# Layer normalisation of pairs of tiles inside the third layer's edge sum, and four result buffers in the last experts

## The edit

The edge sum of the third layer gets `norm=True`: after the two residuals of a pair, VectorE takes the pair's statistics and moments, GpSimd the power, and VectorE writes the two normalised tiles. VectorE's loop is unrolled for this (for the same stage in either form), and TensorE gets twelve matmuls of constants behind its last sum. The router's projection of that layer is called with `normed_in=True` and leaves its own statistics, power and normalisation out. The results and the indices of the last experts get four buffers instead of two, each with its own semaphore.

```diff
+def keep_running(nc, K, bank, n):
+    for _ in range(n):
+        nc.tensor.matmul(K.PS[:, bank, 0:P], K.IDENT[:], K.ONES[:], start=True, stop=True)
...
 def norm_project_stage(...)
-                variance(0)
+                if not normed_in:
+                    variance(0)
                 for c in range(len(chunks)):
-                    if c + 1 < len(chunks):
+                    if c + 1 < len(chunks) and not normed_in:
                         variance(c + 1)
-                    norm(c)
+                    if not normed_in:
+                        norm(c)
...
-                for c, (t0, k) in enumerate(chunks):
+                for c, (t0, k) in enumerate(chunks if not normed_in else ()):
...
-                    pe.wait_ge(normed, c + 1)
+                    if not normed_in:
+                        pe.wait_ge(normed, c + 1)
+                    elif c == 0 and row is not None:
+                        pe.wait_ge(dve, 1)
...
 def edge_sum_stage(...)
+            @block.gpsimd
+            def _(pool):
+                if norm:
+                    with pool.Fori(0, T // 2) as t:
+                        pool.wait_ge(var_ready, t + 1)
+                        nc.gpsimd.tensor_tensor(M[:, 5, :], M[:, 4, :], K.NEG_HALF[:, 0:2], ALU.pow).then_inc(rstd_ready, 1)
...
                         last.then_inc(summed, 1)
+                if norm:
+                    keep_running(nc, K, 7, 12)
...
-                with v.Fori(0, T // 2) as t:
+                for t in range(T // 2):
                     for q in range(2):
                         v.wait_ge(summed, 2 * t + q + 3)
                         v.wait_ge(sum_free, 2 * t + q + 2)
-                        finish(v, link, 2 * t + q, K.PS[:, q, 0:n], 2 * links * t, sum_free, TMP)
-                link.skip(2 * links * (T // 2 - 1))
+                        finish(v, link, 2 * t + q, K.PS[:, q, 0:n], 0, sum_free, TMP)
+                    if norm:
+                        v.wait_ge(sum_free, 2 * t + 4)
+                        for a in range(2):
+                            last = nc.vector.bn_stats(ST[:, a, :], K.X[:, bass.ds(2 * t + a, 1), :].rearrange("p a d -> p (a d)"))
+                        link(last)
+                        nc.vector.tensor_tensor(M[:, 0, :], ST[:, :, 1], ST[:, :, 4], ALU.add)
+                        nc.vector.tensor_tensor(M[:, 1, :], ST[:, :, 1], ST[:, :, 4], ALU.subtract)
+                        link(nc.vector.tensor_tensor(M[:, 2, :], ST[:, :, 2], ST[:, :, 5], ALU.add))
+                        nc.vector.tensor_scalar(M[:, 0, :], M[:, 0, :], 0.5, None, ALU.mult)
+                        link(nc.vector.tensor_tensor(M[:, 3, :], M[:, 1, :], M[:, 1, :], ALU.mult))
+                        link(nc.vector.scalar_tensor_tensor(M[:, 2, :], M[:, 3, :], P / 4.0, M[:, 2, :], ALU.mult, ALU.add))
+                        nc.vector.tensor_scalar(M[:, 4, :], M[:, 2, :], 1.0 / P, LN_EPS, ALU.mult, ALU.add).then_inc(var_ready, 1)
+                        v.wait_ge(rstd_ready, t + 1)
+                        for a in range(2):
+                            tile = bass.ds(2 * t + a, 1)
+                            last = nc.vector.tensor_scalar(K.XN[:, tile, :].rearrange("p a d -> p (a d)"),
+                                                           K.X[:, tile, :].rearrange("p a d -> p (a d)"),
+                                                           M[:, 0, a:a + 1], M[:, 5, a:a + 1], ALU.subtract, ALU.mult)
+                        link(last)
...
 def layer2_gnn(...)
         edge_sum_stage(nc, K, "a2", lambda j: XS[:, j, :], 3 * C, finish, 3,
-                       bufs=lambda sb: (sb("sum", [P, C], F32), sb("s", [P, 2], F32)))
+                       bufs=lambda sb: (sb("sum", [P, C], F32), sb("s", [P, 2], F32)), norm=True)
...
 def moe32_layer(...)
-        norm_project_stage(nc, K, "f2p", K.R[:, 16:48], E, 4, lambda t, k: LG[:, t:t + k, :], bias=K.BR[:, 16:48], loads=loads)
+        norm_project_stage(nc, K, "f2p", K.R[:, 16:48], E, 4, lambda t, k: LG[:, t:t + k, :], bias=K.BR[:, 16:48], loads=loads,
+                           normed_in=True)
...
 def capacity_experts_stage(...)
-        Y = sb("results", [R, 2, B, P], F32)
-        TO = sb("to", [R, 2, B], I32)
+        YRING = 4
+        Y = sb("results", [R, YRING, B, P], F32)
+        TO = sb("to", [R, YRING, B], I32)
...
-                    q, x = e % 2, XE[:, e % XRING]
-                    if e >= 2:
-                        v.wait_ge(stored[q], 16 * B * (e // 2))
+                    q, x = e % YRING, XE[:, e % XRING]
+                    if e >= YRING:
+                        v.wait_ge(stored[q], 16 * B * (e // YRING))
```

More of the change, by code:

```diff
@@ L220, in norm_project_stage @@
 def norm_project_stage(nc, K, name, W, n, per, dest, bias=None, twice=False, affine=False, row=None,
-                       loads=(), arrival=None, fill=None, rows_in=None):
+                       loads=(), arrival=None, fill=None, rows_in=None, normed_in=False):
     ctx, sb, sem = open_stage(nc, name)
@@ L512, in edge_sum_stage @@
 def edge_sum_stage(nc, K, name, moving, n, finish, links, bufs=None, adj=None, landing=None, ahead=None,
-                   store=None):
+                   store=None, norm=False):
     ctx, sb, sem = open_stage(nc, name)
@@ L533, in edge_sum_stage @@
         passed, stored = sem("passed"), sem("stored")
+        var_ready, rstd_ready = sem("var_ready"), sem("rstd_ready")
+        ST, M = (sb("stats", [P, 2, 6], F32), sb("moments", [P, 6, 2], F32)) if norm else (None, None)
         with nc.Block(no_gpsimd_drain=True) as block:
+            @block.gpsimd
[4 more added lines that the diff above has]
+                        nc.gpsimd.tensor_tensor(M[:, 5, :], M[:, 4, :], K.NEG_HALF[:, 0:2], ALU.pow).then_inc(rstd_ready, 1)
             @block.sync
@@ L2608, in capacity_experts_stage @@
         summed, freed, y_ready, dve, values = sem("summed"), sem("freed"), sem("y_ready"), sem("dve"), sem("values")
-        stored, in_first = [sem("stored0"), sem("stored1")], sem("in_first")
+        stored, in_first = [sem(f"stored{q}") for q in range(YRING)], sem("in_first")
         slots = D["slots3"]
@@ L2624, in _ @@
                 for e in range(E):
-                    q = e % 2
+                    q = e % YRING
                     if e < E - 1:
@@ L2633, in _ @@
                             .then_inc(stored[q], 16)
-                for q in range(2):
-                    pool.wait_ge(stored[q], 16 * B * E // 2)
+                for q in range(YRING):
+                    pool.wait_ge(stored[q], 16 * B * E // YRING)
             @block.sync
```

## The program it belongs to

```python
def _layernorm(x, axis=-1, eps=1e-05):
    m = jnp.mean(x, axis=axis, keepdims=True)
    v = jnp.var(x, axis=axis, keepdims=True)
    return (x - m) / jnp.sqrt(v + eps)

def _L2_gnn_ref(X, A, W_fc, b_fc, w_att, b_att):
    H = X @ W_fc + b_fc
    scores = (H @ w_att[:d])[:, None] + (H @ w_att[d:])[None, :] + b_att
    alpha = jax.nn.softmax(jnp.where(A > 0, scores, -1e9), axis=1)
    return alpha @ H

def _L2_ffn_ref(x, router_w, router_b, W1, b1, W2, b2):     # 32 experts, one for each node
    idx = jnp.argmax(x @ router_w.T + router_b, axis=-1)
    h = jax.nn.relu(jnp.einsum('nd,ndh->nh', x, W1[idx]) + b1[idx])
    return jax.nn.relu(jnp.einsum('nh,nhd->nd', h, W2[idx]) + b2[idx])
...
x = x + _L2_gnn_ref(_layernorm(x), adj, ...)
x = x + _L2_ffn_ref(_layernorm(x)[None], ...)[0]
x = x + _L3_gnn_ref(_layernorm(x), adj, ...)
x = x + _L3_ffn_ref(_layernorm(x)[None], ...)[0]            # 8 experts with a capacity
```

## Where the time went without the edit

| | before |
|---|---|
| median of three runs | 2064.57 us |
| profiled execution's own time | 2063.99 us |
| its span | 2062.2 us |
| mean granted TensorE clock | 0.908 |
| busy TensorE matmul / weight load | 1675.9 us (81%) / 1316.7 us (64%) |
| busy VectorE / ScalarE / GpSimd | 1353.9 us (66%) / 963.8 us (47%) / 414.5 us (20%) |

### Its profile

The page is one execution under the profiler, slowest core; times in us unless marked ns, Lnnn a source line. Parts: engine busy times, 40 slices in busy tenths (PEclk is TensorE's granted clock), DMA queues, the critical chain, the costliest instruction groups (busy, mean ns, idle before and its releaser), DMA issues. The chain is left out here.

```text
span 2062.2 us, 32389 instructions
## 1 busy us (share of the span) xinstructions
PE 1675.9 (81%) x10527; PEld 1316.7 (64%) x10528; DVE 1353.9 (66%) x3358; ACT 963.8 (47%) x1124; POOL 414.5 (20%) x439
## 2 busy tenths in 40 slices
PE   4499788888983798669999967993798897799676
PEld 2255455555552686569999966882455676799665
DVE  4754899999998435565666664456424546678747
ACT  1433899999992253433333323331432343665322
POOL 1000000000000347112333345662001001002335
PEclk9699999999996599879999988997897898899888
DMA  4886422222271126740000005652000000400142
GB/s 155 349 319 226 90 60 60 60 60 60 60 129 41 50 70 170 211 130 1 11 10 10 15 17 166 194 179 66 0 0 23 0 0 0 113 12 32 50 112 69
DMA packets 156147, 174.28 MB, mean 85 GB/s; under 512 B 71864, under 2 KB 135426, under 8 KB 151960
## 3 DMA queue, kind: packets, MB, share of 16 engines
q1 hardware_dynamic: 141679, 136.91, 23.1%
q0 software_dynamic: 13808, 33.86, 5.1%
q10 hardware_dynamic: 576, 2.52, 0.3%
HBM read 125.00 MB, written 50.91 MB: 85 GB/s over the span
## 5 line engine op out<-in xcount | busy, mean ns | idle before, releaser
L718 ACT ACTIVATE head_loop_step<-head_loop_scores,head_loop_bigd 128x1664 fp8e4<-128x1664 f32 x232 | 371.0, 1671 | 18.4 <-DVE head_loop_masked L741 16.7
L783 PE MATMUL psum<-head_loop_masked,head_loop_parts 128*102 128x512 fp8e4 (+1 forms) x1664 | 329.4, 350 | 52.4 <-DVE head_loop_masked L741 50.9
L783 PEld LDWEIGHTS psum<-head_loop_masked,head_loop_parts 128*102 128x102 bf16 x1664 | 185.1, 130 | 192.7 <-issue 97.8
L741 DVE TENSOR_TENSOR head_loop_masked<-head_loop_step,edge 128x416 uint32<-128x416 uint32 x416 | 224.7, 584 | 2.2 <-ACT head_loop_step L718 1.9
L760 DVE TENSOR_SCALAR head_loop_step<-head_loop_scores,head_loop_negd 128x1664 uint8<-128x1664 f32 x184 | 198.7, 1080 | 4.4 <-DMA head_loop_scores<-head_scores 4.4
L1192 ACT ACTIVATE cosine_probs<-psum 128x512 f32<-128x512 f32 x169 | 101.0, 598 | 207.8 <-PE psum L1353 206.6
L1376 PEld LDWEIGHTS psum<-g_x,cosine_masked 128*128 128x128 f32 x1352 | 174.2, 191 | 11.6 <-DVE cosine_masked L1226 3.8
L1376 PE MATMUL psum<-g_x,cosine_masked 128*128 128x129 f32 x1352 | 180.3, 276 | 0.2
L1353 PE MATMUL psum<-normed_t,g_qt 128*128 (+1 forms) x684 | 177.3, 383 | 3.8 <-DVEq L1219 3.8
L1226 DVE SCALAR_TENSOR_TENSOR cosine_masked<-edge,cosine_probs 128x512 f32<-128x512 f32 (+1 forms) x169 | 121.5, 719 | 80.0 <-ACT cosine_probs L1192 41.3
L1778 PE MATMUL psum<-g_hp,weighted_weights 128*128 128x129 f32 x1352 | 159.0, 278 | 5.8 <-DVE weighted_weights L1718 5.6
(11 more groups left out here) (438 smaller groups left out, 2798.9 us busy)
## 6 DMA issues: line engine op xcount, KB each, us to landing
edge<-in_adj SPq DMA_DIRECT2D x14, 1664.0 KB, 9.6
expert_slots<-zero SPq DMA_DIRECT2D x1, 14784.0 KB, 54.2
head_loop_scores<-head_scores SPq DMA_DIRECT2D x16, 832.0 KB, 4.6
head_loop_parts<-head_parts SPq DMA_DIRECT2D x16, 663.0 KB, 7.5
normed<-in_adj SPq DMA_DIRECT2D x6, 1664.0 KB, 8.5
g_a<-in_adj SPq DMA_DIRECT2D x6, 1664.0 KB, 8.6
f0m_w<-in_f_w SPq DMA_DIRECT2D x25, 257.0 KB, 3.0
head_parts<-g_xall SPq DMA_DIRECT2D x1, 5304.0 KB
```

What stands on the lines that cost most here:

```text
L718: nc.scalar.activation(ST[:, step % RING, :].bitcast(FP8), SB[:, q, :], ACT.Sigmoid, bias=BD[:, j, h:h + 1], scale=BIG, saturate=False).th ...
L741: nc.vector.tensor_tensor(ME[:, slot, :].rearrange("p (t i) -> p t i", i=P).bitcast(U32), ST[:, step % RING, :].rearrange("p (t i) -> p t ...
L783: last = nc.tensor.matmul(K.PS[0:C, 4 * q + b, 0:n], XH[:, q, j, :], ME[:, masked_slot(q, j), at:at + n].bitcast(FP8), start=(j == 0), sto ...
```

## Expected

TensorE paces the edge sum; a late start and halved clock bound the router's projection. Starting near 1577.2 us, about 11 us long at full clock, it brings the next stage to 1588.7 instead of 1599.57: 10.9 us saved, 2053.8 us, range 2051.0 to 2061.0.

## On the chip

The kernel needs nearly the same time, 0.25% less.

| | before | after |
|---|---|---|
| median of twelve runs each, taken side by side | 2065.66 us | 2059.93 us |
| ratio, 95% interval | | 0.9975, 0.9967 to 0.9984 |
| profiled execution's own time | 2063.99 us | 2059.68 us |
| its span | 2062.2 us | 2057.9 us |

By the ratio, which is taken over the fast runs and so leaves out one execution of the kernel before of 3472.19 us, the change makes the kernel faster by about 5.2 us (0.0025 of 2065.66 us; the two medians lie 5.7 us apart). The forecast was 10.9 us less, 2053.8 us.

What follows compares the result with a forecast made beforehand.

Steps and rivals of the forecast that it cites:

- about 11 us long: Router's projection: 17.76 us of TensorE work halve to about 9; with waits for ScalarE's evictions, last logits about 11 us.
- it should still be full at 1577.2. Then 17.76 us of TensorE work halve.: Router's projection: clock full at its start, about 1577.2 us, so TensorE work shrinks from 17.76 to about 9 us.
- the 5 us of that one row: Gap before the projection, old kernel: clock held some 5 us of TensorE idleness, taken as support for a full clock.
- the prediction's lower case: Router's projection: if the clock falls nevertheless, 2 to 3 us of the saving are left.
- The normalisation of all pairs but the last hides under TensorE's sums: Third layer's edge sum: VectorE's two waits per pair hold 5.75 us, so twelve pairs hide; only the last is exposed.
- For one pair 3.5 us was forecast: Edge sum, one pair: statistics and moments 2.0 us, GpSimd's power 1.01 us, two normalisations and hand-overs 0.5 us.
- The four buffers: Last experts: four result buffers give nothing, as VectorE waits before its results for TensorE, not for a store.

## Review

### Why the prediction was wrong: the clock was full at the start of the projection and fell half a microsecond later

**The main cause.** The change took about 5.2 us off (2065.66 to 2059.93 us, ratio 0.9975, interval 0.9967 to 0.9984) instead of the forecast 10.9 us, because the router's projection ran at half of TensorE's clock. It took 18.30 us from the first transpose to the last logits, of which 17.80 us at a granted clock of 0.50. The forecast had it at 1.00 and about 11 us long. With twenty extra matmuls behind the edge sum instead of twelve, nothing else changed, the clock stayed at 1.00 for the first 10.5 us of the projection, the stage took 12.2 us, and the kernel 2052.97 us (ratio to before 0.9944, 0.9926 to 0.9963). That is 11.6 us saved, and the two intervals do not overlap.

**The step that failed: "it should still be full at 1577.2. Then 17.76 us of TensorE work halve."** The first half held: the clock was 1.00 at 1577.02 us, and the first four transposes took 0.65 us. The second did not follow from it. In the kernel before, the trace shows the clock at 1.00 through about 5 us of idle time and then at 0.50; from this the prediction took that a shorter pause behind the extra matmuls is harmless. But the clock fell at 1577.50 us, after 2.24 us of idle time and 0.48 us of transposes. That is 2.7 us behind the last extra matmul, where in the kernel before the fall came 5.1 us behind the last sum. So the 5 us of that one row were not a time that the clock holds. A second profile with twelve matmuls, that of the changed kernel with two result buffers, shows the same: 2.24 us of idle time, and the fall 0.3 us into the transposes. In these kernels a clock that was still full when the work arrived said nothing of the next microsecond. The kernel without any extra matmuls shows the same from the other side: there the clock was 1.00 through 4.90 us of idle time, fell during the first transposes, the stage took 18.5 us, and the time was 2059.93 us (ratio to before 0.9966, 0.9955 to 0.9977), no other than with them.

What counted was how long TensorE stood still just ahead of the projection. With 0.44 us of idle time in place of 2.24 us the clock held for 10.5 us; the work ahead of that pause differed little, as in each kernel TensorE had been busy without a pause for over 100 us. The waits for ScalarE's evictions inside the stage were the smaller part. With twenty extra matmuls and three more in each of the four waits the clock stayed at 1.00 to the end of the stage, and the kernel took 2052.98 us with these fillings and 2052.97 us without. The clock is read from one or two profiled executions of each; how far the fall moves from execution to execution is not shown. The Trainium skill, "TensorE: Matmul & The Clock Gate", "Part 1: The HAM clock gate", says that the gate sets the clock by how busy TensorE has been recently, at 1.2 or 2.4 GHz. The traces agree as to the two levels, 0.50 and 1.00.

**Once at half, the projection did not bring the clock back.** TensorE was busy 16.60 of 17.80 us, nearly all of it under weight loads (15.43 us), and the granted clock stayed at 0.50 throughout. In the loop of the 32 experts, whose first activation is at 1611.3 us, it was at 0.50 until 1615 us and at 1.00 from there. So the prediction's lower case ("if the clock falls nevertheless, 2 to 3 us are left") was the one that came: counted from the last sum's reading, the next stage began 2.9 us sooner (24.91 instead of 27.76 us). It deserved more weight than a sentence and the tail of the range. That the whole kernel gained 5.2 us and not 2 to 3 comes from terms that the prediction did not have: the 1.4 and 1.2 us of the expert loop and the moved barrier told below, less a late end of the last experts in some executions.

**What held.** The normalisation of all pairs but the last hides under TensorE's sums, as forecast: the edge sum took 108.1 us from its first reading to its last with the normalisation and without. VectorE's busy time in it rose from 30.8 to 54.3 us, and its idle time before a sum, 80.3 us in 26 waits, went down to 46.9 us in 14; 9.7 us went into waits for GpSimd's power. For one pair 3.5 us was forecast; it took 2.9 us, the power on two columns 0.70 us instead of the 1.01 us on four. With this the last logits came 4.2 us sooner, 2.6 us by the earlier start of the projection and 1.6 us by its shorter length. With twenty extra matmuls, where the clock held for most of the stage, 11.6 us were saved (interval 7.6 to 15.3 us), close to the forecast 10.9 us; but that is in part luck. In its profile the next stage began only 8.9 us sooner, as the projection took 12.2 us instead of the forecast 11 and a barrier moved in front of that stage; gains elsewhere made up the rest.

**The four buffers.** Predicted to give nothing, and so they did. The kernel before with them alone took 0.9996 of the time (0.9986 to 1.0005), and the changed kernel with two buffers 0.9974, with four 0.9975.

**What else moved.** A barrier between stages that clears used semaphores came to lie in front of the route of the 32 experts, where the idle time rose from 0.40 to 1.74 us, and no longer in front of the fourth layer, where it fell from 1.49 to 0.33 us. The loop of the 32 experts became 1.4 us shorter (109.8 instead of 111.2 us from its first to its last activation): VectorE's idle time that no other engine ended, at the twelve turns of that loop, fell from 3.1 to 1.9 us. All five kernels with the changed edge sum show it and the two without it do not; why was not tried. In the last experts GpSimd issued its scatters late in the profiled execution, 1.8 us at the end. This came with two and with four buffers, and was absent in the profiles of two other four-buffer variants of the changed kernel, the one without extra matmuls and the one with filled waits, so the buffers are not its cause. What is remains open. The Trainium skill, "SBUF — State Buffer", section "SBUF: two separate sides", says that GpSimd cannot write the descriptors of its DMAs while an operation of VectorE in a 2-port mode holds the port pair that they share. VectorE was at work during the late issues (1.47 us where 1.00 us is usual), and the five issues after its last operation took 1.00 us each. But no run here took that work away, and no trace shows which of its operations hold the ports.

### What to carry to other kernels

When work is moved off a path so that TensorE can go on sooner, read the granted clock behind the gap as well as at its end, and cover the gap with matmuls right up to the next real one: eight more of 0.23 us were worth about 6 us here, and the first twelve, with 2.24 us of idle time left behind them, nothing that could be measured. A stage of weight loads and short matmuls may run to its end at half the clock once it has lost it, so forecast it at both clocks and ask which the row behind the gap supports. More buffers are worth nothing where the waits in the profile name another engine than the store.

### What the runs showed of the hardware that was not expected

The granted clock fell while TensorE was busy, in the middle of four transposes, both after 4.90 us of idle time and after twelve matmuls and 2.24 us of idle time. 16.60 us of work in 17.80 us did not raise it again, while the same kind of work kept it at 1.00 for 10.5 us when it came there at full speed with TensorE idle for only 0.44 us. The issue of one of GpSimd's indirect DMAs took 1.00 us as a rule, at most 1.37 us in executions without a lag and up to 1.48 us in those with one. A pause between GpSimd's groups of five that was 2.65 us when VectorE's results ended it was between 2.25 and 3.63 us when nothing did that the profile shows.
